# Adding the experts' rows onto the output by indirect transfers, instead of a combining step at the end

**Trace summary.** The page is one execution under the profiler, slowest core; times in us unless marked ns, Lnnn a source line. Parts: engine busy times, 40 slices in busy tenths (PEclk is TensorE's granted clock), DMA queues, the critical chain, the costliest instruction groups (busy, mean ns, idle before and its releaser), DMA issues. The chain is left out here.

```text
span 2246.1 us, 46242 instructions
## 1 busy us (share of the span) xinstructions
PE 1983.8 (88%) x16341; PEld 1275.8 (57%) x16341; DVE 1560.7 (69%) x4433; ACT 824.4 (37%) x1679; POOL 1259.0 (56%) x1223
## 2 busy tenths in 40 slices
PE   2587999999999899999989999998999999847991
PEld 1345665565654465665645665664565656537991
DVE  6988787777774467677636766774577777775665
ACT  3666666556563112111111222221121122226991
POOL 2065664565500577777537777772767777742441
PEclk7589999999999999999989999999999999968996
DMA  5256676675744698877648887884887766523235
GB/s 137 65 155 181 202 220 200 186 225 180 210 148 140 209 279 263 250 246 229 193 156 284 277 266 254 263 266 137 261 266 227 211 204 212 144 78 104 93 95 189
DMA packets 211689, 443.95 MB, mean 198 GB/s; under 512 B 40881, under 2 KB 137150, under 8 KB 209795
## 3 DMA queue, kind: packets, MB, share of 16 engines
q1 hardware_dynamic: 138291, 273.04, 38.9%
q0 software_dynamic: 61408, 156.79, 23.0%
q10 hardware_dynamic: 11760, 11.08, 1.9%
HBM read 336.54 MB, written 103.89 MB: 196 GB/s over the span
## 5 line engine op out<-in xcount | busy, mean ns | idle before, releaser
L1447 POOL DMA_INDIRECT n_BIG<-n_xd,n_SIDX x1080 | 1118.5, 1036 | 763.3 <-DMA n_xd<-n_BIG 297.4
L1913 PE MATMUL n_PS<-n_BIG 125*128 125x500 f16 x4800 | 1143.3, 378 | 25.5 <-DVE n_BIG L1581 21.3
L1913 PEld LDWEIGHTS n_PS<-n_BIG 125*128 125x128 f16 x4800 | 431.9, 98 | 426.2 <-issue 31.2
L1932 PEld LDWEIGHTS n_PS<-n_OW,n_BIG 128*128 128x128 f16 x4320 | 248.5, 97 | 153.0 <-DMA n_BIG<-n_xd,n_SIDX 22.3
L1932 PE MATMUL n_PS<-n_OW,n_BIG 128*128 128x84 f16 (+21 forms) x4320 | 287.4, 200 | 17.7 <-DMA n_BIG<-n_xd,n_SIDX 15.1
L1627 DVE TENSOR_TENSOR n_ST<-n_PS,n_INVB 128x500 f32<-128x500 f32 x200 | 200.7, 1045 | 125.7 <-PE n_PS L1913 72.5
L1952 PE MATMUL n_PS<-n_BIG,n_tabs 128*128 128x256 f16 x2400 | 284.6, 276 | 0.0
L1952 PEld LDWEIGHTS n_PS<-n_BIG,n_tabs 128*128 128x128 f16 x2400 | 238.4, 99 | 30.8
L1338 ACT ACTIVATE n_tabs<-n_ST 128x1000 f16<-128x1000 f32 x100 | 103.9, 1039 | 343.0 <-DVE n_ST L1627 312.9
L1349 ACT ACTIVATE n_U<-n_U 125x256 f32<-125x256 f32 x100 | 41.4, 414 | 442.8 <-DVE n_U L1663 420.8
L1322 ACT ACTIVATE n_BIG<-n_PS 128x500 f16<-128x500 f32 x300 | 162.9, 577 | 96.5 <-PE n_PS L1884 96.1
(11 more groups left out here) (276 smaller groups left out, 2224.1 us busy)
## 6 DMA issues: line engine op xcount, KB each, us to landing
n_BIG<-n_a SPq DMA_DIRECT2D x175, 625.0 KB
n_a<-n_BIG SPq DMA_DIRECT2D x12, 3125.0 KB, 11.5
n_xg<-n_tabs SPq DMA_DIRECT2D x53, 481.9 KB
n_INVB<-n_ind SPq DMA_DIRECT2D x100, 250.0 KB
n_BIG<-n_xd,n_SIDX POOLq DMA_INDIRECT x1080
n_BIG<-in_L_ffn_W_dram SPq DMA_DIRECT2D x32, 512.0 KB
n_xd<-n_BIG SPq DMA_DIRECT2D x75, 112.0 KB
n_whl<-n_BIG SPq DMA_DIRECT2D x16, 512.0 KB
```

What stands on the lines that cost most here:

```text
L1447: e.indirect_dma_start(m.GR[:, g % GS, :], None, m.XD[l % 2][:, :], bass.IndirectOffsetOnAxis(ap=m.SIDX[:, i:i + 1], axis=0)).then_inc(s[f ...
L1913: ins = e.matmul(m.bank(2 * p + h, 0, W), m.xps[l % 2][0:TN, part, D * k + 128 * h:D * k + 128 * h + 128], m.RA[0:TN, c.slot_of(n), W * (k ...
L1932: ins = e.matmul(m.bank(2 * p + h, at, c.width[q]), m.GR[:, g % GS, D * part + 128 * h:D * part + 128 * h + 128], ow, start=(first == 0 an ...
```

**Old kernel.**

| | before |
|---|---|
| median of 3 runs | 2247.17 us (2245.53 to 2254.45) |
| the profiled execution | 2247.88 us, span 2246.1 us |
| busy, share of the span | PE 88%, DVE 69%, POOL 56%, ACT 37% |
| 2045 to 2195 us: busy of 150.00 us | PE 150.00, DVE 95.47, ACT 141.55, POOL 59.12 |
| 2207 to 2247 us: busy of 40.00 us | PE 0.00, DVE 22.46, ACT 0.00, POOL 0.00; DMA share 0.75 |

**Task.**

```python
x = x + gnn(layernorm(x), ...)             # 4 layers
xn = layernorm(x) * gamma + beta           # 3125 x 256
logits = xn @ Wr + br                      # 8 experts
top_vals, top_idx = top_k(logits, 2)
w = softmax(top_vals)                      # two gate shares of a node
y = 0
for e in range(8):
    h = gelu(xn @ W1[e] + b1[e])           # 256 -> 512
    y += (h @ W2[e] + b2[e]) * w_full[:, e]
x = x + y
```

**Change tried.** The row in XG carries, beside the node's number, its gate share (4 bytes more). After the eviction VectorE multiplies the block by that share. GpSimd adds the rows to the output in DRAM by indirect transfers that accumulate, and skips rows whose number lies outside of the output (padding has the number 3125). X with the graph part is stored to the output already when a tile has been added, by SyncE. A node can occur in two experts, so the first two blocks of an expert wait until the last transfers of the expert before have landed; the counts for this wait are worked out beside the table of blocks. The ring has three buffers, not four. The load of YG, the weighted additions and the stores at the end are gone. The scatter into XG waits for the gate shares too.

```diff
-YS = 4
+YS = 3
+RG = 516
...
+        elif what == "ra6":
+            t = c.done[3 * T + i][1]
+            e.wait_ge(s["x1"], i + 1)
+            for p, n in ROWS:
+                e.dma_start(a["out"][TN * t + p:TN * t + n, :], m.X[p:n, t, :]).then_inc(s["out"], 16)
...
-    wait_outputs_ready(e, s, YS)
-    for t in range(T):
-        for p, n in ROWS:
-            e.dma_start(m.two(t)[p:n].rearrange("p j d -> p (j d)"), gathered(m, t)[p:n]).then_inc(s[f"g{load_group(t)}"], 16)
     e.wait_ge(s["out"], 32 * T)
+    for i in range(YS):
+        e.wait_ge(s[f"yb{i}"], 16 * len(range(i, NB, YS)))
...
             e.wait_ge(s["pos_made"], i // RT + 1)
+            e.wait_ge(s["gate"], i // RT + 1)
...
+    e.wait_ge(s["ti_made"], 1)
+    e.wait_ge(s["out"], 32 * T)
     for b in range(NB):
+        before = [e.value_load(m.TW[0:1, i - 1, b:b + 1], min_val=16, max_val=16 * ((b - i) // YS + 1))
+                  for i in range(1, YS) if i <= b]
         e.wait_ge(s["ybv"], b + 1)
-        e.indirect_dma_start(m.YG[:, :], bass.IndirectOffsetOnAxis(ap=m.IDX[:, b % 4:b % 4 + 1], axis=0),
-                             m.YB[:, b % YS, :], None).then_inc(s[f"yb{b % YS}"], 16)
+        if b >= YS:
+            e.wait_ge(s[f"yb{b % YS}"], 16 * (b // YS))
+        for i, done in enumerate(before):
+            e.wait_ge(s[f"yb{(b - 1 - i) % YS}"], done)
+        e.indirect_dma_start(a["out"][:, :], bass.IndirectOffsetOnAxis(ap=m.IDX[:, b % 4:b % 4 + 1], axis=0),
+                             m.YB[:, b % YS, :], None, bounds_check=N - 1, oob_is_err=False, compute_op=ALU.add
+                             ).then_inc(s[f"yb{b % YS}"], 16)
...
-        e.scalar_tensor_tensor(m.YB[:, b % ys, :], m.bank(3 + b % 3, 0, D), m.FSC[:, 1, bass.ds(expert(b, 0), 1)],
-                               m.B2F[:, bass.ds(expert(b, 1), D)], ALU.mult, ALU.add).then_inc(s["ybv"], 1)
+        row = e.scalar_tensor_tensor(m.YB[:, b % ys, :], m.bank(3 + b % 3, 0, D), m.FSC[:, 1, bass.ds(expert(b, 0), 1)],
+                                     m.B2F[:, bass.ds(expert(b, 1), D)], ALU.mult, ALU.add)
+        if ring:
+            q.did(row)
+            q.then()
+            row = e.tensor_scalar(m.YB[:, b % ys, :], m.YB[:, b % ys, :], m.GT[:, b % 4:b % 4 + 1], None, ALU.mult)
+        row.then_inc(s["ybv"], 1)
...
             if b >= 4:
-                e.wait_ge(s[f"yb{b % ys}"], 16 * ((b - 4) // ys + 1))
+                e.wait_ge(s[f"yb{(b - 4) % ys}"], 16 * ((b - 4) // ys + 1))
             rows_of = m.XB[:, b % 4, 2 * D:RW].bitcast(I32)
             if ring:
-                e.tensor_scalar(m.IDX[:, b % 4:b % 4 + 1], rows_of, float(b % YS), None, ALU.max).then_inc(s["idx"], 1)
+                q.did(e.tensor_copy(m.GT[:, b % 4:b % 4 + 1], m.XB[:, b % 4, RW:RG].bitcast(F32)))
+                e.tensor_scalar(m.IDX[:, b % 4:b % 4 + 1], rows_of, -1.0, float(N), ALU.mult, ALU.add
+                                ).then_inc(s["idx"], 1)
```

More of the change, by code:

```diff
@@ L65 @@
 xo0 xo1 x1 xn xh_hi xh_lo xh_iota xh rxt xnt lg sm2 rexp sel rpos posd pos_made
-cnt_mm bi_made ti_made b2 w1_put xbt_mm xbt up gl hh hl dn ybv idx y_last out""".split()
+cnt_mm bi_made ti_made b2 w1_put xbt_mm xbt up gl hh hl dn ybv idx gate out""".split()
 NEARS += [f"slot{i}" for i in range(6)] + [f"row{i}" for i in range(GS)] + [f"scat{i}" for i in range(XHS)]
-NEARS += [f"xb{i}" for i in range(4)] + [f"yb{i}" for i in range(YS)] + [f"g{i}" for i in range(len(LOADED) + 1)]
+NEARS += [f"xb{i}" for i in range(4)] + [f"yb{i}" for i in range(YS)]
 DENSES = """padded edges x_in consts pool_const ev r0 gathered gp_tr vs b1 b1_tr ln hi0 xp oc os slot_free evac
@@ L374, in steps @@
         ROUTE = ("ra", "rr", "ra5", "ra6", "ra7", "rb", "rl", "rc", "rd", "rs")
-        COST = dict(ra=1.2, rr=2.5, ra5=1.0, ra6=0.5, rc=2.9, rd=2.4)
+        COST = dict(ra=1.2, rr=2.5, ra5=1.0, ra6=0.5, rc=2.9, rd=3.2)
         def held(what, n):
@@ L696, in __init__ @@
         self.XD = [dram(f"xd{i}", (N, 2 * D), F16) for i in range(2)]
-        self.XG = dram("xg", (DUMMY + 128, RW), F16)
+        self.XG = dram("xg", (DUMMY + 128, RG // 2), F32)
         self.WHL = dram("whl", (2 * E8, 128, 2048), F16)
         self.MW = dram("mw", (L, 128), F32)
-        self.YG = dram("yg", (YS + 2 * N, D), F32)
-        self.y_rows = self.YG[YS:, :]
         self.AD = dram("a", (c.TD, 128, T * W), F16)
@@ L755, in __init__ @@
         self.DK = tabs[0:T, 2176:2676].bitcast(F16).rearrange("p (b w) -> p b w", b=2)
-        self.ZX = tabs[32:32 + ZROWS, 2176:2176 + RW // 2].bitcast(F16)
+        self.ZX = tabs[32:32 + ZROWS, 2176:2176 + RG // 2]
         self.OS = [tabs[:, 2676 + 256 * i:2932 + 256 * i].bitcast(BF16).rearrange("p (s w) -> p s w", s=4)
@@ L761, in __init__ @@
         self.XNT = wl[:, 1792:2042].rearrange("p (h n) -> p h n", h=2)
-        self.XH = [x[:, 514 * i:514 * i + 514].bitcast(F16).rearrange("p (j d) -> p j d", j=2)
+        self.XH = [x[:, RG * i:RG * i + RG].bitcast(F16).rearrange("p (j d) -> p j d", j=2)
                    for x, i in ((tabs, 0), (tabs, 1), (tabs, 2), (W2HL[:, 4 * 2048:].bitcast(F32), 0))]
-        self.XB = tabs[:, 3072:4100].bitcast(F16).rearrange("p (b d) -> p b d", b=4)
+        self.XB = tabs[:, 3072:3072 + 2 * RG].bitcast(F16).rearrange("p (b d) -> p b d", b=4)
         self.DST = raf[0:TN, 0:800].bitcast(I32)
@@ L810, in __init__ @@
         self.PW = self.INVA[:, :, 0:2]
-        route = tabs[:, 1542:1792]
+        route = tabs[:, 1548:1792]
         self.L8 = route[:, 0:160].rearrange("p (k j e) -> p k j e", k=5, e=E8)
@@ L818, in __init__ @@
         self.two8 = route[:, 228:236].rearrange("p (j w) -> p j w", w=2)
-        self.sm = route[:, 236:248].rearrange("p (k j) -> p k j", k=3)
+        self.sm = sb("sm", [128, 12], F32)[:, :].rearrange("p (k j) -> p k j", k=3)
         self.POS = self.INVA[:, :, 2:4].bitcast(I32)
@@ L841, in __init__ @@
         self.IDX = sb("IDX", [128, 4], I32)
+        self.GT = sb("GT", [128, 4], F32)
+        self.KW = xpf[0:1, 1120:1120 + 5 * NB].rearrange("p (k b) -> p k b", k=5)
+        self.TW = xpf[0:1, 6200:6200 + 2 * NB].bitcast(I32).rearrange("p (k b) -> p k b", k=2)
         self.XBT = xpf[:, 2048:2560].bitcast(F16).rearrange("p (b n) -> p b n", b=2)
@@ L914, in prep_gpsimd @@
     k.did(e.memset(m.onef[:, :], 1.0))
-    k.did(e.iota(m.rows[:, :], [[1, 2]], base=YS, channel_multiplier=2))
+    k.did(e.iota(m.rows[:, :], [[0, 2]], base=N, channel_multiplier=-1))
     k.did(e.memset(m.mh[:, :], -0.5))
@@ L1233, in sync_program @@
             e.dma_start(m.XG[row:row + ZROWS * n, :].rearrange("(a p) d -> p a d", p=ZROWS),
-                        m.ZX.unsqueeze(1).broadcast_to([ZROWS, n, RW])).then_inc(s["zx_out"], 16)
+                        m.ZX.unsqueeze(1).broadcast_to([ZROWS, n, RG // 2])).then_inc(s["zx_out"], 16)
+        elif what == "ra6":
[3 more added lines that the diff above has]
+                e.dma_start(a["out"][TN * t + p:TN * t + n, :], m.X[p:n, t, :]).then_inc(s["out"], 16)
         elif what == "whl":
@@ L1258, in sync_program @@
         row = e.value_load(m.ti[0:1, 0, b:b + 1], min_val=0, max_val=DUMMY)
-        e.dma_start(m.XB[:, b % 4, :], m.XG[bass.ds(row, 128), :]).then_inc(s[f"xb{b % 4}"], 16)
-    wait_outputs_ready(e, s, YS)
-    for t in range(T):
-        for p, n in ROWS:
-            e.dma_start(m.two(t)[p:n].rearrange("p j d -> p (j d)"), gathered(m, t)[p:n]).then_inc(s[f"g{load_group(t)}"], 16)
+        e.dma_start(m.XB[:, b % 4, :].bitcast(F32), m.XG[bass.ds(row, 128), :]).then_inc(s[f"xb{b % 4}"], 16)
     e.wait_ge(s["out"], 32 * T)
+    for i in range(YS):
+        e.wait_ge(s[f"yb{i}"], 16 * len(range(i, NB, YS)))
 def wait_outputs_ready(e, s, ys):
@@ L1271, in wait_outputs_ready @@
         e.wait_ge(s[f"yb{i}"], 16 * (NB // ys))
-def load_group(t):
-    return sum(1 for first in LOADED if t >= first)
 def gathered(m, t):
@@ L1427, in experts_scalar @@
                      scale=m.fsc[:, bass.ds(expert(b, 0) + 24, 1)]).then_inc(s["hh"], 1)
[L1429 to L1432, removed]
 def gpsimd_program(e, a, c, m, s):
@@ L1462, in gpsimd_program @@
                 e.indirect_dma_start(m.XG[:, :], bass.IndirectOffsetOnAxis(ap=m.POS[0:TN, i, j:j + 1], axis=0),
-                                     m.XH[i % XHS][0:TN, j, :], None).then_inc(s[f"scat{i % XHS}"], 16)
+                                     m.XH[i % XHS][0:TN, j, :].bitcast(F32), None).then_inc(s[f"scat{i % XHS}"], 16)
+    e.wait_ge(s["ti_made"], 1)
+    e.wait_ge(s["out"], 32 * T)
     for b in range(NB):
+        before = [e.value_load(m.TW[0:1, i - 1, b:b + 1], min_val=16, max_val=16 * ((b - i) // YS + 1))
+                  for i in range(1, YS) if i <= b]
         e.wait_ge(s["ybv"], b + 1)
-        e.indirect_dma_start(m.YG[:, :], bass.IndirectOffsetOnAxis(ap=m.IDX[:, b % 4:b % 4 + 1], axis=0),
-                             m.YB[:, b % YS, :], None).then_inc(s[f"yb{b % YS}"], 16)
+        if b >= YS:
[5 more added lines that the diff above has]
```

(22 more changed lines are left out.)

**Outcome.** Run time went up by 0.81%.

| | before | after |
|---|---|---|
| median | 2246.77 us (10 runs, 2244.08 to 2255.62) | 2266.96 us (10 runs, 2262.73 to 2270.76) |
| profiled execution, span | 2247.88 us, 2246.1 us | 2264.61 us, 2262.9 us |
| start of the first block's scatter | 2049.64 | 2059.36 |
| start of the last block's scatter | 2203.47 | 2254.35 |
| from there to the end of the span | 42.6 us | 8.5 us |

The kernel became 0.8% slower: ratio 1.0081, 95% interval [1.0066, 1.0095]. The two traces divide the difference into three parts. (A "scatter" is here the transfer of one block's rows, which now adds; it has "landed" when its end is signalled.) The first scatter starts 9.7 us later; the 55 intervals from the first scatter to the last take 195.0 us instead of 153.8, 41.2 us more; what follows the last scatter is 34.1 us shorter.

What follows compares the result with a forecast made beforehand. TensorE was taken to set the expert stage's pace, 2.87 us a block, with a tail without matmuls after it. 36 us less 1 less 11 gave 24 us gained: 2223 us, between 2207 and 2250.

Steps and rivals of the forecast that it cites:

- The tail: After the last scatter: loads, additions and stores without matmuls go, 36 us gained.
- The loop: Expert stage, index write to landing over two blocks: with a landing of 4.2, 0.25 us over per block, 13 us.
- halving the cost by slack: Expert stage: two blocks of slack in TensorE take half the cost of late landings, leaving 11 us.
- the changes of expert: Expert stage, seven places where a scatter waits for the one before to land: 1.3 us each, 9 us at most.
- The ordered waits: Scatters held for earlier landings, counted only at the seven expert changes: 9 us at most.
- Ahead of the stage: Before the expert stage, the row scatter waits for the gate: 1 us lost.
- The way to the slower side: Expert stage: a landing of 6.5 us makes 4.3 us a block, 76 us more, ending near 2290 us; slower 0.16.

**Why the prediction was wrong.**

The main cause of the slower kernel is a wait that the change left as it was, while it made the transfer that it waits for longer. VectorE writes the indices of a block into one of four columns, and must first see the scatter landed that read this column four blocks before. With plain writes that landed 2.6 us after their start (the median), this cost VectorE 5.2 us in all; with adding transfers it cost 63.8 us, and the 55 intervals between the scatters of the 56 blocks took 195.0 us instead of 153.8. With eight index columns, and nothing else changed, the kernel took 2230.2 us instead of 2267.0, which is faster than the 2248.8 of the kernel before in the same runs.

I had forecast a gain of 24 us; the traces show 16.8 us lost. The 41 us between are 30 in the expert stage, 9 ahead of it and 2 at the tail.

Point by point:

- **The tail: right, to 2 us.** I counted 36 us for the loads, weighted additions and stores that go; from the last scatter's start to the end the traces show 42.6 us before and 8.5 after, 34.1 less.
- **The loop was named, and one of its terms was too small.** The loop spans two blocks: index write, low half, eviction, multiplication, scatter, landing, next index write, against 5.74 us that TensorE takes for two blocks. I had 2.1 us from index write to scatter and 4.2 to the landing, together 6.3, or 0.25 us too much for each block. The landing was sized right: the 21 that VectorE waited for on the chain that ended last took 3.8 to 4.7 us, 4.2 in the mean. (In the stretch around 2115 us, where two blocks took 7.06 us, it was 4.6.) The other term measured 2.5. The scatter came 0.28 us after the eviction before and comes 0.78 us after the multiplication now. This later start stays when the transfers write instead of adding (0.79) and when GpSimd waits for no block before (0.76); there the first three transfers, which do not wait for a buffer either, started 0.77 to 0.90 after. What is left of the edit at this transfer is the check of bounds, which was not tried alone. With 2.5 and 4.2 the loop is 6.7 us, 0.48 too much for each block, twice what I had.
- **The step that failed: halving the cost by slack.** I took 13 us for the loop and 9 us for the changes of expert, where a scatter waits for the one before, and let two blocks of slack in TensorE absorb half, 11 us in all. The expert stage grew by 41.2 us. Without the halving my 22 us would still have been 19 short. An estimate from the terms above leaves no room for it: 53 blocks of 0.48 us are 25, the changes of expert 9, the first three waits of the stage (next point) 7, together 41. The runs bear out the sum better than its parts: eight index columns alone took 33 us off the 55 intervals, more than the 25, as they also let the stage catch up behind a wait. Slack of a few blocks can pay a delay once: with eight index columns, the scatters behind a delayed one followed 1.9 to 2.5 us apart. It can't pay a loop that is longer in every round.
- **The ordered waits: those at the start were missed, and all of them are worth little.** GpSimd holds the first blocks of an expert until the transfers before have landed, as a node can occur in two experts. I counted the seven changes of expert. Blocks 1 to 3 of the stage wait too, 4.9 to 5.1 us apart in the trace, as the count that stands for "no wait" is 16, which is the first use of the buffer. Without any of the ordered waits, adding into rows of their own, the kernel still took 2259.7 us: they are worth 7 to 9 us while the index wait stands, in runs that spread over 22 us, and once it is gone no more than the spread shows (2230.2 to 2227.3).
- **Ahead of the stage: 1 us foreseen, 9.7 seen.** In the kernel before, the row scatter of the last full batch of tiles into XG started 0.30 us after its positions were there (2012.00 to 2012.30), now 2.1 us after (2019.47 to 2021.57), and the last tile waits for their landing: 1.8 us, where I had 1. VectorE's copies of the gate shares behind the rows end 0.9 us after the positions; for the 1.2 us from there to the start the profile names no releaser. The last graph layer, from the end of its first tile to that of its last, took 408.3 us in the one trace before and 410.9 to 413.4 in the five with the change, with the early stores of x and another order of the routing work in it. Which of the two it is was not tried. Another 5 us stand already ahead of the first of these tiles (1594.6 to 1599.5 us), and stay open. In the four other traces of kernels with the change, the first scatter started later still, at 2061.3 to 2067.2 us against 2049.6 in the one trace before. So a part of the tail's gain is lost ahead of the stage in all five: with eight columns and without the ordered waits the 55 intervals took only 2.0 us more than before and the tail was 35 us shorter, yet the span fell by 19.6 us (2246.1 to 2226.5) and not by 33.
- **The way to the slower side was the right one, at another size.** I gave it a chance of 0.16 and put it as a landing of 6.5 us. It needed no such landing: 4.2 us in the mean were enough, since the rest of the loop was longer and nothing absorbed it.

The timeline with the positions (L1747), the gate copies (L1757) and the first row scatter of that last full batch, after:

```profile
2019.30 0.17 DVE L1747 CAST n_INVA<-n_tabs 125x8 int32<-125x8 f32 x1
...
2019.99 0.31 DVE L1757 COPY n_tabs<-n_INVA 125x2 f32<-125x2 f32 x3
2020.21 0.16 DVE L1757 COPY n_BIG<-n_INVA 125x2 f32<-125x2 f32 x1
...
2021.57 1.18 POOL L1458 DMA_INDIRECT n_xg<-n_tabs,n_INVA  x1 [25.74 <-issue]
```

That the addition itself makes the transfer longer was shown by writing instead of adding, with all waits and bounds kept: the landings that VectorE waited for on the chain took 3.3 us in the mean where those that add took 4.2, and the kernel 2234.7 us. Of the 0.9 us between them, as much as 0.58 can be GpSimd's own time for a transfer, which was 0.99 us instead of 1.57 and is counted in the landing. The Trainium skill, in "DMA: Bandwidth & Descriptors", section "Rules for kernel authors", says that an accumulating transfer reads its destination and writes it later, with nothing to hold the bytes in between, and that one has to wait for the earlier transfer's semaphore. The longer landing agrees with a read ahead of the write, though the traces do not show that read by itself; the ordered waits of this kernel are that rule, and they were not where most of the time went.

**What to carry to other kernels.**

When a transfer gets longer, list every buffer whose reuse waits for its landing, the small ones too: here four columns of indices, 16 bytes a partition, set the pace of a stage of 195 us, and four columns more gave back 37 us. A loop that goes through a landing is compared with the time of as many blocks as it spans; if it is longer, the whole difference is paid in each round, and slack elsewhere only delays it. A large row in a table of waits need not be a cost: GpSimd's 60.7 us of waiting for earlier transfers gave 7 to 9 us when taken away, since another engine's wait stood behind them.

**What the runs showed of the hardware.**

- An adding indirect transfer of 128 rows of 1 KB keeps GpSimd for 1.57 us (median), a plain one with the same bounds for 0.99. The plain one of the kernel before, without bounds, took 1.17.
- Adding transfers can be in flight together at this rate: with eight index columns they followed at 2.87 us within an expert, with a landing of 3.9 us in the median.
- In 8 of the 56 adding transfers of the changed kernel, GpSimd's time was over 2 us (up to 2.33) instead of 1.57, and VectorE's multiplication, where it ran beside one, took 0.60 instead of 0.35 (at 2113.89). With eight columns alone 8 of 56 were over 2 us too; with eight columns, rows of their own and no ordered waits none took more than 1.64 us, and no multiplication more than 0.37. The cause was not tried.
